# When the loads of the later stages' weights are issued: W1, output and FFN weights behind GpSimd's low halves of x

### Which function is being tuned?

```python
def _L0_conv_ref(x, ...):                        # attention block, 8 heads of 64
    x = group_norm_nchw(x, gn1_scale, gn1_offset)
    qkv = einsum('nchw,oc->nohw', x, w_qkv) + b_qkv
    ...
    att = softmax(einsum('nhtd,nhsd->nhts', q * scale, k * scale), axis=3)
    y = einsum('nhts,nhsd->nhtd', att, v)
    ...
    out = einsum('nchw,oc->nohw', y, w_out) + b_out
    return x + group_norm_nchw(out, gn2_scale, gn2_offset)

x = _L0_conv_ref(x, ...)
t = _to_tokens(x)
t = t + _L1_attn_ref(_ln_t(t), g, wq, wk, wv, wo)   # linear attention; wq, wk, wv are W1
t = t + _L1_ffn_ref(_ln_t(t), weight, bias)         # sign of the FFN weights, clip, round
```

### What was edited?

SyncE issues the FFN weights' load no longer behind the pairs' loads. Behind the constants it waits until GpSimd has counted `xl_p` to 2, and then issues W1 (2 MB), the output weights (1 MB) and the FFN weights (1 MB), in this order. Destinations, sizes, semaphores and all that the other engines do are unchanged.

```diff
@@ -291,12 +291,13 @@
             sp.dma_start(RP[:, T:3 * T], w_v).then_inc(wv_in, 16)
             for j in range(1, PAIRS):
                 sp.dma_start(w_pair[j], w_pairs[j].rearrange("p (i w) -> p i w", i=2)).then_inc(wp_in[j], 16)
-            sp.dma_start(w_ffnin, w_ffn).then_inc(ffn_in, 16)
             for dst, src in ((ident[:], ident_d), (sel[:].rearrange("p c m -> p (c m)"), sel_d), (zeps[:], zeps_d),
                              (kmask[:].rearrange("p c m -> p (c m)"), kmask_d)):
                 sp.dma_start(dst, src).then_inc(c_in, 16)
+            sp.wait_ge(xl_p, 2)
+            sp.dma_start(R1[:], w_1).then_inc(w1_in, 16)
             sp.dma_start(w_outin, w_out).then_inc(wout_in, 16)
-            sp.dma_start(R1[:], w_1).then_inc(w1_in, 16)
+            sp.dma_start(w_ffnin, w_ffn).then_inc(ffn_in, 16)
```

### Where does the old version spend its time?

The page is one execution under the profiler, slowest core; times in us unless marked ns, Lnnn a source line. Parts: engine busy times, 40 slices in busy tenths (PEclk is TensorE's granted clock), DMA queues, the critical chain, the costliest instruction groups (busy, mean ns, idle before and its releaser), DMA issues.

```text
span 336.5 us, 7598 instructions; the slowest of 8 cores (333.9 to 336.5 us)
## 1 busy us (share of the span) xinstructions
PE 311.2 (92%) x3160; PEld 165.1 (49%) x3160; DVE 238.9 (71%) x391; ACT 236.1 (70%) x338; POOL 207.9 (62%) x117
## 2 busy tenths in 40 slices
PE   0179999999999999999999999999999999999992
PEld 0124444343356655666656566654455444445541
DVE  2689568769577767777777748822887878886695
ACT  1181477857879999999999988803386894856473
POOL 3069954998989999999999997710032000321154
PEclk9999999999999999999999999999999999999999
DMA  7999282000002020202000010000000000000014
GB/s 161 305 335 340 72 213 52 2 1 0 2 0 51 3 49 2 49 2 49 5 3 2 2 34 2 2 2 0 2 1 2 1 0 2 0 2 0 2 72 180
DMA packets 6258, 16.86 MB, mean 50 GB/s; under 512 B 1232, under 2 KB 2768, under 8 KB 5584
## 3 DMA queue, kind: packets, MB, share of 16 engines
q1 hardware_dynamic: 6080, 16.11, 16.7%
q10 hardware_dynamic: 144, 0.26, 0.2%
HBM read 11.10 MB, written 2.10 MB: 39 GB/s over the span
## 4 chain that ended last, share of the span: by engine, by line
PE 85%; DVE 6%; DMA 3%; ACT 2%; issue 2%; SPq 0%; POOL 0%; DVEq 0%; POOLq 0%
PE PS L519 16%; PE PS L343 11%; PE PS L344 11%; PE PS L345 11%; PE PS L443 5%; PE PS L539 5%; PE PS L541 4%; PE PS L543 4%; DMA xn<-in_xT 3%; PE PS L391 3%; PE PS L402 2%; DVE PS L1611 1%; PE PS L668 1%; PE PS L644 1%; PE PS L651 1%
## 5 line engine op out<-in xcount | busy, mean ns | idle before, releaser
L1297 DVE TENSOR_REDUCE mx<-PS 128x1 f32<-128x1024 f32 x64 | 78.0, 1224 | 34.4 <-PE PS L443 32.7
L1173 POOL TENSOR_TENSOR RP<-RP 128x1024 f16<-128x1024 f32 (+2 forms) x32 | 61.7, 1934 | 3.1 <-ACT RP L946 3.0
L519 PE MATMUL PS<-R 64*128 64x512 f16 x384 | 52.5, 377 | 1.1 <-DVE RP L1379 0.6
L539 PE MATMUL PS<-V,RP 128*128 128x65 f16 x384 | 39.0, 193 | 0.0
L541 PE MATMUL PS<-V,RP 128*128 128x64 f16 x384 | 38.9, 195 | 0.0
L543 PE MATMUL PS<-V,RP 128*128 128x65 f16 x384 | 38.8, 192 | 0.0
L539 PEld LDWEIGHTS PS<-V,RP 128*128 128x128 f16 x384 | 35.4, 96 | 3.9 <-issue 3.4
L541 PEld LDWEIGHTS PS<-V,RP 128*128 128x128 f16 x384 | 35.5, 97 | 0.1
L543 PEld LDWEIGHTS PS<-V,RP 128*128 128x128 f16 x384 | 35.6, 99 | 0.0
L940 ACT ACTIVATE RP<-PS 128x1024 f32<-128x1024 f32 x30 | 30.8, 1028 | 4.9 <-PE PS L519 4.9
L946 ACT ACTIVATE RP<-PS 128x1024 f16<-128x1024 f32 x33 | 33.8, 1025 | 0.0
(11 more groups left out here) (248 smaller groups left out, 832.8 us busy)
## 6 DMA issues: line engine op xcount, KB each, us to landing
R<-in_w SPq DMA_DIRECT2D x1, 2048.0 KB, 20.2
R<-R SPq DMA_DIRECT2D x8, 256.0 KB, 3.1
out<-R SPq DMA_DIRECT2D x7, 256.0 KB, 2.1
xn<-in_xT SPq DMA_DIRECT2D x3, 512.0 KB, 8.0
RP<-in_w_pairs SPq DMA_DIRECT2D x3, 512.0 KB, 13.4
RP<-in_w_v SPq DMA_DIRECT2D x1, 1024.0 KB, 12.9
R<-in_w_ffn SPq DMA_DIRECT2D x1, 1024.0 KB, 17.8
R<-in_w_out SPq DMA_DIRECT2D x1, 1024.0 KB, 17.3
```

The costliest lines, as they stand in the source:

```text
L519: ins = pe.matmul(PS[:, 2 * (g % 2) + i, :], keys, queries, start=n == 0, stop=n == 3)
L539: pe.matmul(dst, Ph[g % 4][:, a], V[:, kt, h * VW:h * VW + YW], start=(kt == 0 and q == 0), stop=False, skip_group_check=True)
L1173: nc.gpsimd.tensor_tensor(Pl[g % 4][:, cols], P32[g % 3][:, cols], Ph[g % 4][:, cols], ALU.subtract).then_inc(plo, 1)
L1297: vec.tensor_reduce(mx[:, h % 2, tt:tt + 1], PS[:, mx_bank(x):mx_bank(x) + 2, :], AX.XY, ALU.max).then_inc(mx_red, 1)
```

### How long did it take before?

| | before |
|---|---|
| time, median of 3 runs | 338.59 us |
| the profiled execution: its own time, its span | 338.58 us, 336.5 us |
| PE busy | 311.2 us (92%) |
| DVE, ACT, POOL busy | 238.9, 236.1, 207.9 us |
| queue q1: packets, MB | 6080, 16.11 |
| chain that ended last, share of PE, DMA | 85%, 3% |

### What did the forecast say?

The prediction took the first 50 us as bound by x's arrival, then by TensorE. With 0 removed and 0 added on the path that sets the end, it forecast 338.6 us, range 337.5 to 340.2 us.

### Faster or slower?

The edit cost 1.6% of the run time.

With the change the kernel takes 343.75 us (median of 10 executions, 341.62 to 345.09) against 338.3 us before (337.8 to 338.91): a ratio of 1.0156, with a 95% interval of 1.0134 to 1.0178. Some executions on record, of the kernel before among them, show a lower granted clock on several cores of the chip and are longer by 6% and more, and no ratio here counts them.

The account below looks back on a forecast made before the run.

Parts of the forecast that it names:

- the three loads stand behind x and carry nothing that TensorE waits for early: At the start, the moved loads are issued behind x on the same queue; no gain expected for x, V or pair weights.
- W1, output and FFN weights arrive with some 5 us to spare: Last byte of the late loads at about 39 to 41 us; ScalarE asks for W1 and output weights from 45.67 us.
- the copies of head 0 land at 42 to 44 us: Copies issued at 38.57 us, behind the late loads' tail, land before TensorE wants them at 45.07 us; 0 added.
- The sum: Late loads set off at 26.6 us; 4.2 MB at 336 GB/s take 12.5 us, ending at about 39 to 41 us.
- The strongest way to the other side: Loads slower than 336 GB/s, head 0's copies landing at 46.5 us: TensorE stands still about 1.5 us, 340.1 us; slower: 0.24.

### Why was the prediction wrong?

The main cause of the measured 5.4 us (343.75 against 338.3 us) is this: the copies that move head 0's Q and K rows to the other half of the partitions are issued at 36 to 39 us, and with the change the last part of the late 4 MB of weights is still in flight then (on the slowest core some 2.8 MB had moved by 37 us, so by my estimate 1.4 MB were left). The copies land up to 3.9 us after TensorE wants them, TensorE works in order and stands still, and its clock then runs at the lower level for up to 6 us, which costs up to 2.8 us more.

- Forecast: 338.6 us, no change, with 340.2 us as the upper bound. Measured 343.75 us, outside the range.
- That the three loads stand behind x and carry nothing that TensorE waits for early: right. With the new order but no delay the kernel took 339.1 us (ratio 1.0003), and with a delay some 2.5 us smaller 338.74 us (ratio 0.9998), so there was nothing to gain at the start.
- That W1, output and FFN weights arrive with some 5 us to spare: too good, but harmless. They were to be there at 39 to 41 us; on the slowest core the FFN weights landed at 45.8 us, and ScalarE waited for none of the three.
- That the copies of head 0 land at 42 to 44 us, where TensorE wants them at 45.07 us, so that 0 is added: this is the step that failed. They landed at 47.6 us on the slowest core, and on five of eight cores after TensorE wanted them. The sum took 4.2 MB at 336 GB/s without a pause from 26.6 us. In the trace the slowest core issued the loads at 25.81 us and moved nothing until 28 us, 1.4 us behind the start that the sum took; the mean rate from there to 41 us, 289 to 335 GB/s, was near the estimate, and 4.1 MB had moved by then. But the last load was complete only at 45.8 us, with some of what was issued behind it served sooner, and the copies 1.8 us later still. So the sum lacked the late start, 1.4 us, and the tail behind the mean rate, over 4 us; the rate was nearly right.
- The strongest way to the other side was named as this very collision, with 1.5 us of standing still and 340.1 us. The mechanism was right, though not for the reason given (a rate under 336 GB/s), and its terms were not: the wait is 3.8 us on the slowest core, not 1.5 us, and the clock's fall behind it, 2.8 us, was left out altogether. Holding the copies back in the kernel before, with all weights early, gave 343.2 us with waits of 2.8 to 3.0 us on every core and the granted clock at 0.58 of full speed behind them, on the slowest core: late copies are enough for 4.3 us. Putting the output and FFN weights behind the copies, with W1 as late as in the change, gave 339.55 us (ratio 1.002) and no wait for the copies: with those 2 MB out of their way all but 0.2% comes back.
- The chance that the prediction gave to a slower kernel, 0.24, was small for what it rested on: a margin of 1 to 3 us behind a transfer of 12 us, where the slowest of eight cores sets the time. In 11 executions of the changed kernel 40 of the 44 pairs of neighbouring cores had exactly one core over 337 us, the other four both.

That the copies had to share a queue with the loads was not the point, as far as one run shows. With the copies on ScalarE's queue, and the W_o load (1 MB) no longer behind them, the kernel took 346.72 us, and a copy took 10.1 us to land. The page "DMA: Bandwidth & Descriptors" of the Trainium skill (section "Issuing engines are not separate DMA queues") says that DMAs of all issuing engines end up on the same 16 DMA engines and interleave, and the trace agrees. Why this was even slower than the changed kernel stays open; the copy landed 5.4 us behind the last of the late weights, so the W_o load is a candidate.

### What carries over to other kernels?

Before a load is moved to a later time, list every small transfer that will be issued while it is in flight, and who waits for that transfer in order; the loads' own deadlines are the lesser part. Give the margin room for a late start (here 2.2 us from issue to the first bytes) and for a tail behind the mean rate (here over 4 us), both on the slowest core, and add to any wait of TensorE what the clock may cost behind it (here 1.7 to 2.8 us for waits of 2.0 to 3.9 us). If loads have to be late, put the small urgent transfers in front of them in time; another queue didn't bring them past here.

### What did the runs show of the hardware?

- Neighbouring cores may pull against each other. At 29 to 33 us of the changed kernel cores 3, 4 and 6 moved 391, 408 and 399 GB/s, and their neighbours 2, 5 and 7 moved 324, 328 and 319 GB/s: 715 to 736 GB/s for each two. The page "HBM Reference" of the Trainium skill (section "Specifications (TRN2)") gives about 716 GB/s for a pair of cores that share a domain; the three pairs are within 3% of that. The fourth pair does not fit: cores 0 and 1 moved 246 and 287 GB/s, 533 together, and both had W1 only after 10.3 us. No run here changed what the neighbour does, so this is read from the traces and not shown by a test. In the three pairs the core that issued first (24.8 to 25.2 us against 25.6 to 25.8 us) had W1 after 7.6 to 7.8 us, the other after 10.0 to 10.3 us.
- From the issue of a load on an idle queue to its first bytes it took up to 2 us and more, and the cores differ: core 2 issued at 25.81 us and moved nothing until 28 us, cores 5 and 7 (25.77, 25.57 us) neither; core 3 issued at 25.18 us and moved its first bytes in the stretch from 26 us, as did cores 0 and 1 (25.71, 25.42 us). Why is open.
- The clock does not fall behind every wait. On core 7 of the changed kernel a wait of 1.7 us left it at 1.00 (3.66 us to the next row maxima), on core 1 one of 2.0 us brought it to 0.58 at 45 to 49 us (5.35 us to the next).
- The length of the slow spell varies too: 5.1 to 5.3 us between the row maxima with waits of 2.8 to 3.0 us in the kernel with held copies, 5.1 to 6.6 us with the copies on ScalarE's queue.
